# Scores at every fifth product with a gap of sixteen, X sums in two parts, two W2 loads earlier, and the last accumulation in halves

## The chip, the cores and the metric

One Trainium2 chip, all eight cores. Each core runs the same program on its own 2048 tokens of the batch of eight; nothing passes between cores. The metric is the device time of the slowest core in microseconds, as the median over runs.

## The reference

A layer with attention and a gated feed-forward part, both on the same normalized input, on x of shape (8, 2048, 2048):

```python
xn = _layernorm(x)
qf = xn @ Wq.T ; kf = xn @ Wk.T                      # rank 64, the same for all 16 heads
scores = einsum('hr,bir,bjr->bhij', ones, qf, kf)    # so one score matrix serves every head
attn = softmax(scores)
v = xn @ Wv.T                                        # by heads: attn @ v, then @ Wo.T
hidden = silu(xn @ W1.T) * (xn @ W3.T)               # 2048 -> 8192
hidden = fwht(hidden)                                # Walsh-Hadamard over 8192
out = x + attention + hidden @ W2.T
```

## The kernel before

All heads share one score matrix, so attention is A (xn B) with A the 2048 x 2048 softmax and B = Wv.T Wo.T. The Hadamard transform is folded into W2. Each large product is cut in 2 x 2 blocks and done with seven block products in place of eight; sums of blocks are formed by VectorE before, and the results are combined by VectorE and ScalarE after. Everything is bf16 into f32 accumulators.

**Stage 1** (to about 274 us) forms B (line 1063), normalizes x and puts it transposed into `xq` (seven blocks of 8 x 1024 columns; blocks 0 to 3 are X itself, 4, 5, 6 and 1, 2 become sums, two of them in place), and forms qf and kf. The half of B that is wanted later goes through `bs` slots 0 (even columns j) and 1 (odd j) to DRAM (`s_wb`, line 345); its last column goes through `wbl` and `wbh` (lines 349 and 350). Slots 0 and 1 of `bs` lie where block 6 of `xq` comes to lie: the part of it for d = 0 to 3 on slot 0, for d = 4 to 7 on slot 1. `x_sums(6)` and `x_sums(2)` (line 584) therefore wait for all stores from both slots; `wb_sums(7)` (lines 559 to 564) follows them.

**Stage 2** (274 to 504 us) forms U = xn B: 16 groups g of seven products, pos 0 to 6. Counting them by q = 7g + pos gives 112. A product (line 1135) is eight 128 x 128 by 128 x 512 matmuls. Groups 0 to 7 use one half of B's columns, groups 8 to 15 the other, whose seven blocks SyncE loads from `s_wb` during group 7 (line 365), each as soon as product (7, pos) has read the old one. Products 4, 5 and 6 of a group add onto the banks of products 0, 1 and 3, so each waits until that bank has been copied (lines 945 and 948, ScalarE: the copies `r2` of product 0 and `r3` of product 1) or combined (line 670, VectorE). Product 3 of group 0 waits for `xs_done` 20, all X sums.

Between these products TensorE does the sixteen row blocks of the score matrix (line 1099: four matmuls into the other four banks). The list `SCORE` says ahead of which product each comes: 0, 6, 12, 18, 24, 30, 36, 42, 49, 55, 61, 67, 73, 79, 85, 91. VectorE takes the row maximum (line 706), ScalarE two exponentials (line 924), VectorE the sum and reciprocal (lines 630, 635), ScalarE scales the row (line 931); after every second one VectorE forms the block sums of A (lines 643 to 648) and ScalarE stores them (lines 912, 914). Each engine's order is written out by q: maximum and exponentials at the score's q, sum and scaling at q + 4, A sums at q + 6, store at q + 8. A score waits for the exponentials of the one before it.

```python
            for q in range(7 * NG):
                g, pos = divmod(q, 7)
                if q in SCORE:
                    exponent(SCORE.index(q))
                if q - 4 in SCORE:
                    scale_rows(SCORE.index(q - 4))
                if q - 8 in SCORE and SCORE.index(q - 8) % 2 == 1:
                    store_a(SCORE.index(q - 8) // 2)
                if pos == 0:
                    eng.wait_ge(u_full, uf(g, 0))
```

**Stage 3** (504 to 2140 us) does the up and gate products (line 1244), and between them the folds of W2 (line 1193). GpSimd loads raw weights (line 470; 0 and 1 wait for the stores of A, 2 and 3 for the stores of U) and W2 (line 478; the first waits for the last product of stage 2). Its queue is in order: raw 0 to 3, then W2. VectorE's weight sums (line 691) wait for the raw weights and stand ahead of the last combination of stage 2. The first fold comes after the 15th product of the stage.

**Stage 4** (2140 us to the end) does hidden x W2 and A x U in 14 pairs of four 128 x 1024 tiles (line 1271); after each tile VectorE adds it to an accumulator (line 834) and at the last use ScalarE's queue stores it (line 1048).

Of the kernel before, what the change touches and what calls it, by code (L numbers as in the profile page):

```python
# [28 lines left out]
UX = (1, 0, 4, 2, 3, 5, 6)  # L29
UB = (0, 1, 2, 6, 3, 4, 5)  # L30
NG = 16
SCORE = [49 * i // 8 for i in range(16)]

# [79 lines left out]
def build_program():  # L113
# [210 lines left out]
    def adds(n, tt):  # L324
        k, of = divmod(n, 7)
        whole = sum(len(DADD[i]) for i in DPOS)
        return 4 * (k * whole + sum(len(DADD[i]) for i in DPOS[:of])) + (tt + 1) * len(DADD[DPOS[of]])

    with nc.Block() as block:
# [107 lines left out]
        def _(eng):  # L437
# [39 lines left out]
                    eng.wait_ge(fold_full, 2 * (n - 4) + 2)  # L477
                eng.dma_start(out=cols(w2b, n % 4, 2048), in_=w2[n]).then_inc(w2_in[n % 4], 16)

            for n in range(4):  # L480
                load_raw(n)
            n1 = 0
            for u in range(NU):
                for f in folds(u + 2):
                    if f < NB:
                        load_w2(n1)
                        n1 += 1
                n = 2 * (u // 4 + 2) + u % 2
                if u % 4 >= 2 and n < 2 * NP:
                    load_raw(n)  # L490
# [20 lines left out]
        def _(eng):  # L511
# [55 lines left out]
            def x_sums(blk):  # L567
                if blk == 5:
                    xt_evicted(eng)
                    eng.wait_ge(ln_norm, TT)  # L570
                if blk == 4:
                    evicted(eng, ("qk", 1))
                if blk == 6:
                    eng.wait_ge(wb_out[0], 16 * 4)
                    eng.wait_ge(wb_out[1], 16 * 3)
                if blk == 1:
                    evicted(eng, ("qk", 1))
                    eng.wait_ge(xs_done, 4)
                if blk == 2:
                    eng.wait_ge(xs_done, 16)  # L580
                p0, p1, op = {5: (0, 1, ALU.add), 1: (1, 3, ALU.subtract), 4: (0, 3, ALU.add),
                              6: (2, 3, ALU.add), 2: (2, 0, ALU.subtract)}[blk]
                for d in range(0, 8, 2):
                    eng.tensor_tensor(out=xquarter(blk, d), in0=xquarter(p0, d), in1=xquarter(p1, d),  # L584
                                      op=op).then_inc(xs_done, 1)

            def xquarter(i, d):
                return xq[:, i * 8192 + d * 1024:i * 8192 + (d + 2) * 1024]

            evict_wvo(0)  # L590
            evict_wvo(2)
            for g in range(len(TILES)):
# [15 lines left out]
                if g == QK_AT + 1:  # L608
                    x_sums(1)
                    x_sums(4)  # L610
            x_sums(6)
            x_sums(2)
            wb_sums(7)


            def right_sums(v, base, b12, b21, done):
# [81 lines left out]

            for q in range(7 * NG):
                g, pos = divmod(q, 7)  # L700
                if q in SCORE:
                    i = SCORE.index(q)
                    eng.wait_ge(sc_full, 4 * i + 4)
                    if i >= 2:
                        eng.wait_ge(sc_exp, 2 * i - 2)
                    eng.reduce_max(out=negm[:, i % 2:i % 2 + 1], in_=ps[:, 2048:4096], axis=AXX,  # L706
                                   negate=True).then_inc(negm_done, 1)
                if q - 4 in SCORE:
                    softmax_end(SCORE.index(q - 4))
                if q - 6 in SCORE and SCORE.index(q - 6) % 2 == 1:  # L710
                    a_sums(SCORE.index(q - 6) // 2)
# [110 lines left out]

            for n in range(14):
                m = DPOS[n % 7]
                for tt in range(4):
                    eng.wait_ge(pair_full, 4 * n + tt + 1)
                    if tt == 0:
# [10 lines left out]
        def _(eng):  # L838
# [93 lines left out]

            for q in range(7 * NG):
                g, pos = divmod(q, 7)
                if q in SCORE:
                    exponent(SCORE.index(q))
                if q - 4 in SCORE:
                    scale_rows(SCORE.index(q - 4))
                if q - 8 in SCORE and SCORE.index(q - 8) % 2 == 1:
                    store_a(SCORE.index(q - 8) // 2)  # L940
                if pos == 0:
                    eng.wait_ge(u_full, uf(g, 0))
                    if g >= 1:
# [97 lines left out]
            for n in range(14):  # L1041
                m, s = DPOS[n % 7], n // 7
                if m in DLAST:
                    qd = DLAST[m]
                    for tt in range(4):
                        r0 = (qd // 2) * 1024 + s * 512 + tt * 128
                        eng.wait_ge(acc_add, adds(n, tt))
                        eng.dma_start(out=out[r0:r0 + 128, (qd % 2) * 1024:(qd % 2 + 1) * 1024],
                                      in_=acc[qd * 4 + tt][:]).then_inc(o_out[qd], 16)
            for qd in range(4):  # L1050
                eng.wait_ge(o_out[qd], 16 * 8)

        @block.tensor
        def _(eng):
# [48 lines left out]
            def u_product(g, pos):  # L1103
                hf, i = divmod(g, 8)
                if hf == 0 and i == 0:
# [5 lines left out]
                        eng.wait_ge(s1_free[1], s1_tenants[1])  # L1111
                        eng.wait_ge(xs_done, 12)
                    if pos == 3:
                        eng.wait_ge(xs_done, 20)
                if g == 8:
                    eng.wait_ge(wb_in[pos], 16)
                if g >= 1:
# [138 lines left out]
            for n in range(NGRP):  # L1256
# [4 lines left out]
                for tt in range(4):  # L1261
# [4 lines left out]
                            eng.wait_ge(comb, step(NU - 1, "c11"))  # L1266
                    if i == 0 and k >= 1:
                        eng.wait_ge(acc_add, adds(k - 1, tt))
                    for kk in range(8):
                        for c in range(2):  # L1270
                            mm = eng.matmul(ps[:, PAIR[tt] * 1024 + c * 512:PAIR[tt] * 1024 + (c + 1) * 512],  # L1271
# [41 lines left out]
```

## Time and profile before

| | |
|---|---|
| median of 3 runs | 3113.12 us (3113.08 to 3115.17) |
| the profiled execution | 3121.78 us; span of its slowest core, core 0: 3120.2 us |
| spans of cores 0 to 7 | 3120.2, 3117.2, 3114.6, 3104.5, 3113.2, 3108.7, 3110.3, 3101.3 us |
| mean granted TensorE clock | 0.996 to 0.998 of 2.4 GHz |
| busy on core 0 | TensorE 3048.6, VectorE 1400.7, ScalarE 774.4, GpSimd 125.5 us |

All views are of core 0. Matmuls are pipelined: a row's duration includes its drain, so the pace is read from the starts of successive rows, and some matmul records are missing from the counts. PEld are TensorE's weight loads, DVE is VectorE, ACT ScalarE, POOL GpSimd, SP SyncE; a name with q is that engine's queue, where DMAs issue.

### The profile page before, as it was taken

Reading aid. Unit: us, or ns where it says so; the run is one execution under the profiler, and the core shown is the slowest. Engines: PE = TensorE matmul, PEld = TensorE weight load, DVE = VectorE, ACT = ScalarE, POOL = GpSimd, SP = SyncE. Lnnn points to the kernel's source line nnn. Section 1 sums busy time; section 2 is a strip of 40 time slices with the busy share of each in tenths; the row PEclk is TensorE's granted clock in tenths of the full one; section 3 lists DMA queues with packets and bytes.
Section 4 is the critical chain, followed back from the end, with each engine's and each line's share of the span. In section 5 each row is a group of like instructions: output and inputs, shape, how many; then the busy total and the mean of one; then the engine's idle time right before and its main releaser. Section 6 shows DMA issues by size and latency. Waiting matters only on the chain.

```text
span 3120.2 us, 40443 instructions; the slowest of 8 cores (3101.3 to 3120.2 us)
## 1 busy us (share of the span) xinstructions
PE 3048.6 (98%) x14680; PEld 1357.6 (44%) x14976; DVE 1400.7 (45%) x2177; ACT 774.4 (25%) x979; POOL 125.5 (4%) x241
## 2 busy tenths in 40 slices
PE   7998999999999999999999999999999999999999
PEld 3453334444444444444444444444444444444444
DVE  1445665555555555576777777773111200111110
ACT  1353442333333333243343434330000000000000
POOL 3100000000000000000000000000000000000000
PEclk9999999999999999999999999999999999999999
DMA  9992468878787878478777777667999999886761
GB/s 173 203 216 61 168 215 174 169 169 163 169 167 164 174 161 176 110 191 182 204 190 202 192 200 198 190 172 228 300 286 298 288 318 276 265 263 222 257 228 68
DMA packets 320031, 628.18 MB, mean 201 GB/s; under 512 B 73824, under 2 KB 244832, under 8 KB 292576
## 3 DMA queue, kind: packets, MB, share of 16 engines
q1 hardware_dynamic: 183312, 344.02, 35.4%
q0 software_dynamic: 34128, 143.15, 28.7%
q10 hardware_dynamic: 102400, 138.42, 12.9%
q8 instruction: 125, 2.05, 0.3%
q14 instruction: 66, 0.54, 0.1%
HBM read 532.73 MB, written 204.47 MB: 236 GB/s over the span
## 4 chain that ended last, share of the span: by engine, by line
PE 92%; DMA 3%; issue 2%; DVE 2%; POOL 1%; ACT 1%; ACTq 0%; DVEq 0%; POOLq 0%; SPq 0%
PE ps L1244 48%; PE ps L1271 31%; PE ps L1063 6%; PE ps L1135 5%; PE ps L1193 2%; DMA t1b<-s_t 1%; DMA w2b<-w 1%; DVE xq L584 1%; DMA bs<-s_wb 0%; PE ps L1083 0%; PE ps L1167 0%; DMA wvb<-wvb_ 0%; DVE negm L706 0%; POOL wob L439 0%; POOL wvab L450 0%
## 5 line engine op out<-in xcount | busy, mean ns | idle before, releaser
L1244 PE MATMUL ps<-xq,wset 128*128 128x512 bf16 x5000 | 1145.3, 379 | 9.2 <-issue 2.2
L1271 PE MATMUL ps<-db,da 128*128 128x512 bf16 x4390 | 962.4, 379 | 4.7
L1244 PEld LDWEIGHTS ps<-xq,wset 128*128 128x128 bf16 x5120 | 493.9, 98 | 620.9 <-issue 37.9
L1271 PEld LDWEIGHTS ps<-db,da 128*128 128x128 bf16 x4480 | 438.4, 98 | 528.6
L834 DVE TENSOR_TENSOR acc<-acc,ps 128x1024 f32<-128x1024 f32 x96 | 113.4, 1218 | 851.5 <-PE ps L1271 792.5
L1244 PE MATMUL ps<-xq,raw 128*128 128x512 bf16 x2007 | 481.2, 380 | 7.7 <-ACT sil L974 4.0
L1244 PEld LDWEIGHTS ps<-xq,raw 128*128 128x128 bf16 x2048 | 197.3, 98 | 255.3 <-issue 25.1
L1135 PE MATMUL ps<-bs,xq 128*128 128x512 bf16 x877 | 200.3, 386 | 20.8 <-ACT rbuf L945 10.0
L1063 PE MATMUL ps<-wob,wvb 128*128 128x512 bf16 x873 | 196.3, 381 | 4.4 <-DMA wvb<-wvb_ 3.2
L1001 ACT ACTIVATE wst<-ps 128x1024 bf16<-128x1024 f32 x128 | 131.7, 1029 | 129.7 <-PE ps L1193 119.5
L985 ACT ACTIVATE t1ev<-ps 128x1024 bf16<-128x1024 f32 x128 | 123.9, 1022 | 146.5 <-PE ps L1193 146.5
L966 ACT ACTIVATE rbuf<-ps 128x512 f32<-128x512 f32 x128 | 75.6, 590 | 303.7 <-PE ps L1244 284.6
L1135 PEld LDWEIGHTS ps<-bs,xq 128*128 128x128 bf16 x896 | 86.9, 99 | 133.6 <-issue 36.7
L1063 PEld LDWEIGHTS ps<-wob,wvb 128*128 128x128 bf16 x896 | 87.3, 98 | 106.6 <-issue 6.1
L783 DVE TENSOR_TENSOR rbuf<-ps,rbuf 128x512 f32<-128x512 f32 x64 | 44.2, 691 | 192.1 <-PE ps L1244 160.5
L978 ACT ACTIVATE sil<-sil 128x1536 f32<-128x1536 f32 x64 | 95.1, 1486 | 133.0 <-DVE sil L771 130.3
L974 ACT ACTIVATE sil<-ps 128x512 f32<-128x512 f32 x64 | 38.3, 599 | 264.7 <-DVE sil L765 264.7
L470 POOL DMA_DIRECT2D raw<-w x64 | 33.8, 529 | 1563.0 <-PE ps L1244 1224.9
L970 ACT ACTIVATE rbuf<-ps 128x512 f32<-128x512 f32 x128 | 76.9, 601 | 76.4 <-PE ps L1244 66.6
L691 DVE TENSOR_TENSOR wset<-raw 128x2048 bf16<-128x2048 bf16 x64 | 78.1, 1220 | 0.0
L1003 ACT ACTIVATE wsb<-ps 128x512 bf16<-128x512 f32 x128 | 78.0, 609 | 0.0
L696 DVE TENSOR_TENSOR wset<-raw 128x2048 bf16<-128x2048 bf16 x64 | 77.9, 1218 | 0.0
(96 smaller groups left out, 1682.7 us busy)
## 6 DMA issues: line engine op xcount, KB each, us to landing
db<-s_ws SPq DMA_DIRECT2D x70, 2048.0 KB, 12.1
raw<-w POOLq DMA_DIRECT2D x64, 1024.0 KB, 11.2
s_hs<-hid SPq DMA_DIRECT2D x64, 896.0 KB, 6.8
s_ws<-wsb ACTq DMA_DIRECT2D x64, 896.0 KB, 5.6
da<-s_hs SPq DMA_DIRECT2D x56, 1024.0 KB, 14.9
w2b<-w POOLq DMA_DIRECT2D x64, 512.0 KB, 15.3
s_t<-t1ev ACTq DMA_DIRECT2D x64, 512.0 KB, 9.0
t1b<-s_t SPq DMA_DIRECT2D x128, 256.0 KB, 5.8
```

The costliest lines, as they stand in the source:

```text
L691: eng.tensor_tensor(out=o[:, 0:2, :], in0=v[:, 0:3:2, :], in1=v[:, 3:4, :].to_broadcast([128, 2, 1024]), op=ALU.add).then_inc(wsum, 1)
L696: eng.tensor_tensor(out=o[:, 3:5, :], in0=v[:, 2:4, :], in1=v[:, 0:2, :], op=ALU.subtract).then_inc(wsum, 1)
L834: eng.tensor_tensor(out=dst[:], in0=dst[:], in1=buf(PAIR[tt]), op=ALU.add if sign > 0 else ALU.subtract).then_inc(acc_add, 1)
L970: eng.activation(out=cols(rbuf, 1, 512), in_=bank(ubank(u, 1)), func=AF.Copy).then_inc(rcopy, 1)
L978: eng.activation(out=sil[:], in_=sil[:], func=AF.Silu).then_inc(silu_done, 1)
L985: eng.activation(out=blocks(t1ev)[:, 4 * (i % 2) + g:4 * (i % 2) + g + 3:2, :], in_=buf(2 + g).rearrange("p (s x) -> p s x", x=512), func= ...
L1001: eng.activation(out=t[:, h:h + 3:2, :], in_=buf(2 + h).rearrange("p (s x) -> p s x", x=512), func=AF.Copy, scale=float(1.0 / np.sqrt(H))) ...
L1003: eng.activation(out=v[:, base + 6 - h, :], in_=bank(5 + 2 * h), func=AF.Copy, scale=float((2.0 if h else -2.0) / np.sqrt(H))).then_inc(ev ...
L1063: mm = eng.matmul(ps[:, b * 1024 + o * 512:b * 1024 + (o + 1) * 512], lhs, wob[hf][:, k * 1024 + o * 512:k * 1024 + (o + 1) * 512], start= ...
L1135: mm = eng.matmul(bank(xbank(g, pos)), xq[:, c:c + 128], bs[:, (2 + UB[pos]) * 4096 + d * 512:(2 + UB[pos]) * 4096 + (d + 1) * 512], start ...
L1244: mm = eng.matmul(bank(ubank(u, pos)), lhs[:, c * 1024 + d * 128:c * 1024 + (d + 1) * 128], xq[:, XBLK[i] * 8192 + d * 1024 + q * 512:XBLK ...
L1271: mm = eng.matmul(ps[:, PAIR[tt] * 1024 + c * 512:PAIR[tt] * 1024 + (c + 1) * 512], da[slot][:, kk * 512 + tt * 128:kk * 512 + (tt + 1) * ...
```

## The change

- `SCORE` becomes 5, 10, 15, 20, 25, 30, 35, 40, then 56, 61, 66, 71, 76, 81, 86, 91. The row maximum stays at the score's q; exponentials move to q + 2, the sum stays at q + 4, scaling moves to q + 5, A sums to q + 7, the store to q + 9.
- The X sums of blocks 6 and 2 are cut in two parts. `x_sums_high` does d = 4 to 7 and waits for the stores from slot 1 alone. `x_sums_low(c)` does d = 0 to 3 for one half of the token columns, each sum a single instruction of the same 2048 elements per partition; `x_sums_low(0)` comes before `wb_sums(7)` and `x_sums_low(1)` after it. Product 3 of group 0 waits for `xs_done` 18, product 3 of group 4, the first with columns of the other half, for 20.
- GpSimd's queue becomes raw 0, raw 1, W2 0, W2 1, raw 2, raw 3, and then W2 2 and on.
- The last group of stage 4 does each tile's 512-column halves one after the other; VectorE adds and ScalarE's queue stores them by halves.

```diff
-SCORE = [49 * i // 8 for i in range(16)]
+SCORE = [5 + 5 * i + 11 * (i // 8) for i in range(16)]
+ROW_MAX, EXPONENT, ROW_SUM, ROW_SCALE, A_SUMS, A_STORE = 0, 2, 4, 5, 7, 9
...
-            for n in range(4):
+            for n in range(2):
                 load_raw(n)
-            n1 = 0
+            for n in range(2):
+                load_w2(n)
+            for n in range(2, 4):
+                load_raw(n)
+            n1 = 2
...
-                    if f < NB:
+                    if f < NB and f >= n1:
                         load_w2(n1)
...
+            def x_sums_high():
+                eng.wait_ge(wb_out[1], 16 * 3)
+                for d in (4, 6):
+                    eng.tensor_tensor(out=xquarter(6, d), in0=xquarter(2, d), in1=xquarter(3, d),
+                                      op=ALU.add).then_inc(xs_done, 1)
+                for d in (4, 6):
+                    eng.wait_ge(xs_done, 11 + d // 2)
+                    eng.tensor_tensor(out=xquarter(2, d), in0=xquarter(2, d), in1=xquarter(0, d),
+                                      op=ALU.subtract).then_inc(xs_done, 1)
+
+            def x_sums_low(c):
+                xcol = xq[:].rearrange("p (i d t) -> p i d t", i=7, d=8)
+                t = slice(c * 512, (c + 1) * 512)
+                eng.wait_ge(wb_out[0], 16 * 4)
+                eng.tensor_tensor(out=xcol[:, 6, 0:4, t], in0=xcol[:, 2, 0:4, t], in1=xcol[:, 3, 0:4, t],
+                                  op=ALU.add).then_inc(xs_done, 1)
+                eng.wait_ge(xs_done, 17 + 2 * c)
+                eng.tensor_tensor(out=xcol[:, 2, 0:4, t], in0=xcol[:, 2, 0:4, t], in1=xcol[:, 0, 0:4, t],
+                                  op=ALU.subtract).then_inc(xs_done, 1)
...
-            x_sums(6)
-            x_sums(2)
+            x_sums_high()
+            x_sums_low(0)
             wb_sums(7)
+            x_sums_low(1)
...
-                    if pos == 3:
-                        eng.wait_ge(xs_done, 20)
+                    if pos == 3:
+                        eng.wait_ge(xs_done, 18)
+                if g == 4 and pos == 3:
+                    eng.wait_ge(xs_done, 20)
...
+                    if n == NGRP - 1:
+                        for c in range(2):
+                            for kk in range(8):
+                                mm = eng.matmul(bank(2 * PAIR[tt] + c),
+                                                da[slot][:, kk * 512 + tt * 128:kk * 512 + (tt + 1) * 128],
+                                                db[slot][:, kk * 1024 + c * 512:kk * 1024 + (c + 1) * 512],
+                                                start=False, stop=(kk == 7))
+                            mm.then_inc(pair_full, 1)
+                        continue
```

In the three engines' loops over q, the numbers 0, 4, 6 and 8 are replaced by these six names. VectorE's adds and the stores of pair 13 run over c = 0, 1 with 512 columns each.

## Rows read from the trace of the kernel before

**Rows 1.** The page's first part: busy time, share of the span, instructions.

```profile
PE 3048.6 (98%) x14680; PEld 1357.6 (44%) x14976; DVE 1400.7 (45%) x2177; ACT 774.4 (25%) x979; POOL 125.5 (4%) x241
```

**Rows 2.** Busy time by stretch: length, PE, PEld, DVE, ACT, POOL; clock, DMA share, GB/s.

```profile
274.00:377.20 103.20, 92.63 (x422) 39.07 (x431) 72.12 (x112) 47.81 (x63) 0.00 (x0) 0.97 0.33 116
377.20:409.90 32.70, 25.08 (x110) 10.24 (x112) 18.27 (x27) 11.74 (x16) 0.00 (x0) 0.95 0.89 292
409.90:503.70 93.80, 90.75 (x412) 39.41 (x420) 61.99 (x103) 37.12 (x51) 1.06 (x2) 0.98 0.60 173
```

**Rows 3.** TensorE's timeline at stage 2's start: start, duration, what, count [idle before, releaser].

```profile
274.01 0.61 PE L1099 MATMUL ps<-kf,qf 64*128 64x512 bf16 x4
...
282.10 1.89 PE L1135 MATMUL ps<-bs,xq 128*128 128x512 bf16 x8 [2.20 <-DVE xq L584]
290.14 5.61 PE L1135 MATMUL ps<-bs,xq 128*128 128x512 bf16 x16 [6.15 <-ACT rbuf L945]
295.69 0.61 PE L1099 MATMUL ps<-kf,qf 64*128 64x512 bf16 x4
...
306.69 0.60 PE L1099 MATMUL ps<-kf,qf 64*128 64x512 bf16 x4
```

**Rows 4.** Timelines of VectorE and ScalarE in the same stretch.

```profile
272.59 9.37 DVE L584 TENSOR_TENSOR xq<-xq 128x2048 bf16<-128x2048 bf16 x8 [4.00 <-DMA s_wb<-bs]
...
283.55 2.29 DVE L706 TENSOR_REDUCE negm<-ps 128x1 f32<-128x2048 f32 x1
...
285.91 1.28 ACT L924 ACT_TABLE_LOAD   x1 [10.71 <-DVE negm L706]
```

**Rows 5.** TensorE in a stretch after its wait: length, busy, clock, DMA share, GB/s.

```profile
290.00:294.00 4.00, 3.86 (x10) 0.50 0.00 0
```

**Rows 6.** TensorE's timeline in the rest of stage 2.

```profile
335.78 5.34 PE L1135 MATMUL ps<-bs,xq 128*128 128x512 bf16 x24 [1.19 <-DVE usb L670]
...
386.92 5.01 PE L1135 MATMUL ps<-bs,xq 128*128 128x512 bf16 x16 [2.90 <-ACT rbuf L945]
...
409.88 10.48 PE L1135 MATMUL ps<-bs,xq 128*128 128x512 bf16 x40 [2.71 <-DMA bs<-s_wb]
...
473.72 29.51 PE L1135 MATMUL ps<-bs,xq 128*128 128x512 bf16 x133 [0.45 <-ACT rbuf L945]
```

**Rows 7.** SyncE's queue, the chain, and the DMA queue table of 384 to 409.6 us.

```profile
378.93 15.77 SPq L365 DMA_DIRECT2D bs<-s_wb  x7
...
394.38 15.25 DMA bs<-s_wb
...
q10 hardware_dynamic: 1171, 2.08, 21.4%
```

**Rows 8.** Groups of VectorE instructions in stage 2: busy us, mean ns | idle before.

```profile
L706 DVE TENSOR_REDUCE negm<-ps 128x1 f32<-128x2048 f32 x16 | 36.6, 2285 | 2.3 <-PE ps L1099 2.3
...
L670 DVE TENSOR_TENSOR usb<-ps,rbuf 128x512 bf16<-128x512 f32 x16 | 11.0, 687 | 7.1 <-PE ps L1135 7.1
...
L617 DVE TENSOR_TENSOR usb<-usb 128x1024 bf16<-128x1024 bf16 x15 | 10.4, 693 | 1.6
...
L647 DVE TENSOR_TENSOR abuf<-abuf 128x1024 bf16<-128x1024 bf16 x8 | 5.5, 692 | 0.8
```

**Rows 9.** End of stage 2: ScalarE's store, raw weight loads, their landing, VectorE's first weight sum.

```profile
481.49 0.38 ACTq L912 DMA_DIRECT2D s_as<-abuf  x1
...
L470 POOL DMA_DIRECT2D raw<-w x2: 527/536/544, 488.9 to 489.5; - x2
...
DMA to landing us min/median/max: 11.7/14.5/17.4
...
502.29 1.22 DVE L691 TENSOR_TENSOR wset<-raw 128x2048 bf16<-128x2048 bf16 x1
```

**Rows 10.** TensorE's timeline at the first fold.

```profile
533.55 1.07 PE L1193 MATMUL ps<-w2b,cH 64*64 64x512 bf16 x8 [3.73 <-DMA w2b<-w]
```

**Rows 11.** VectorE's last instruction.

```profile
3115.78 1.22 DVE L834 TENSOR_TENSOR acc<-acc,ps 128x1024 f32<-128x1024 f32 x1 [2.23 <-PE ps L1271]
```

More of the change, by code:

```diff
@@ L572, in x_sums @@
                     evicted(eng, ("qk", 1))
-                if blk == 6:
-                    eng.wait_ge(wb_out[0], 16 * 4)
-                    eng.wait_ge(wb_out[1], 16 * 3)
                 if blk == 1:
@@ L578, in x_sums @@
                     eng.wait_ge(xs_done, 4)
[L579 to L582, printed above, removed]
+                p0, p1, op = {5: (0, 1, ALU.add), 1: (1, 3, ALU.subtract), 4: (0, 3, ALU.add)}[blk]
                 for d in range(0, 8, 2):
@@ L700, in _ @@
                 g, pos = divmod(q, 7)
-                if q in SCORE:
-                    i = SCORE.index(q)
+                if q - ROW_MAX in SCORE:
+                    i = SCORE.index(q - ROW_MAX)
                     eng.wait_ge(sc_full, 4 * i + 4)
@@ L707, in _ @@
                                    negate=True).then_inc(negm_done, 1)
[L708 to L711, printed above, removed]
+                if q - ROW_SUM in SCORE:
+                    softmax_end(SCORE.index(q - ROW_SUM))
+                if q - A_SUMS in SCORE and SCORE.index(q - A_SUMS) % 2 == 1:
+                    a_sums(SCORE.index(q - A_SUMS) // 2)
                 u_combine(g, pos)
@@ L824, in _ @@
                 m = DPOS[n % 7]
+                if n == 13:
+                    eng.wait_ge(acc_add, adds(n - 1, 3))
+                    (qd, _), = DADD[m]
+                    for tt in range(4):
+                        for c in range(2):
+                            eng.wait_ge(pair_full, 4 * n + 2 * tt + c + 1)
+                            dst = acc[qd * 4 + tt][:, c * 512:(c + 1) * 512]
+                            eng.tensor_tensor(out=dst, in0=dst, in1=bank(2 * PAIR[tt] + c),
+                                              op=ALU.subtract).then_inc(acc_add, 1)
+                    break
                 for tt in range(4):
@@ L934, in _ @@
                 g, pos = divmod(q, 7)
[L935 to L940, printed above, removed]
+                if q - EXPONENT in SCORE:
+                    exponent(SCORE.index(q - EXPONENT))
+                if q - ROW_SCALE in SCORE:
+                    scale_rows(SCORE.index(q - ROW_SCALE))
+                if q - A_STORE in SCORE and SCORE.index(q - A_STORE) % 2 == 1:
+                    store_a(SCORE.index(q - A_STORE) // 2)
                 if pos == 0:
@@ L1046, in _ @@
                         r0 = (qd // 2) * 1024 + s * 512 + tt * 128
+                        if n == 13:
+                            for c in range(2):
+                                eng.wait_ge(acc_add, adds(n - 1, 3) + 2 * tt + c + 1)
+                                eng.dma_start(out=out[r0:r0 + 128, c * 512:(c + 1) * 512],
+                                              in_=acc[qd * 4 + tt][:, c * 512:(c + 1) * 512]).then_inc(o_out[qd], 16)
+                            continue
                         eng.wait_ge(acc_add, adds(n, tt))
@@ L1050, in _ @@
             for qd in range(4):
-                eng.wait_ge(o_out[qd], 16 * 8)
+                eng.wait_ge(o_out[qd], 16 * (12 if qd == DLAST[DPOS[6]] else 8))
         @block.tensor
@@ L1268, in _ @@
                         eng.wait_ge(acc_add, adds(k - 1, tt))
+                    if n == NGRP - 1:
+                        for c in range(2):
+                            for kk in range(8):
[4 more added lines that the diff above has]
+                            mm.then_inc(pair_full, 1)
+                        continue
                     for kk in range(8):
```

## The prediction, made before the change was run

> **What bounds the kernel.** I read the table of busy times first: TensorE is busy for 3048.6 of 3120.2 us [rows 1], so only its 72 us of idleness, and stretches at half clock, can be won. Then the windows by stage [rows 2]: the change touches the second stage (112 products, numbered q = 7g + pos, of 8 matmuls each, with 16 scores between them), from 274.0 to 503.7 us. There TensorE is idle for 10.6, 7.6 and 3.0 us in three stretches. The timeline of TensorE in that stage [rows 3, 6] says where, and the reader should take each start time against the products between. Seventeen products without a score take 29.51 us [rows 6], so a product takes 1.73 us; six products and a score take 306.69 - 295.69 = 11.00 us [rows 3], so a score costs 0.64 us. Last, the queues and transfers [rows 7, 9, 10] for what is late once TensorE no longer is.
>
> The profiled execution took 3121.8 us, 1.6 above its slowest span; the median of the unprofiled runs is 3113.1, so 8.7 below. The sum is made against the profile, then carried over.
>
> **Start of the stage: -10.8 us.** Before, score 0 comes first (274.01). The fourth product waits 2.20 us for the X sums (pieces of the left operand), then product 4 waits 6.15 us for ScalarE's copy of product 0 [rows 3]. The second wait has three parts: VectorE does eight X sums from 272.59 (they waited for the store of the odd and even B slots) and five sums of the last B column, only then the row maximum at 283.55 [rows 4]; ScalarE then loads its Exp table at 285.91 and does two exponentials ahead of the copy [rows 4]. After the idle time the clock is at 0.50, its lower level of 1.2 GHz [rows 5], and the two products from 290.14 take 5.55 us instead of 3.45: 2.1 us more. From the starts: 2.3 + 6.4 + 2.1 = 10.8.
>
> After: no score before q=5. The four sums on the high half need only the odd slots, stored long before, so they run in the 4.00 us in which VectorE now waits for 272.59 [rows 4]; with 1.15 us each (9.37 / 8) the two low sums for the first columns end at about 275.5, before product 3 at 274.0 + 3 x 1.73 = 279.2. The five B sums follow (277.3), then the other two low sums (279.5). Those are wanted by product 31, some 50 us later, but their place matters: product 2 ends at 279.2 and its combination is behind them on VectorE, 0.3 us late, wanted at q=7. The copies of products 0 and 1 have nothing in front of them on ScalarE. Score 0 at 282.7 gives a maximum by 285.8, table and exponentials to 289.3, the copy for q=7 to 289.9; product 11, which wants it, starts at 294. The same chain is there, with 4 us of margin. The last B store leaves at 277.3 and is waited for by the combination of product 3 at 281: about level, wanted at 285. So I take nothing for it.
>
> **The cadence of five: -2.0 and -2.0 us.** Before, TensorE waits 1.19 and about 0.45 us in the first half, and the same again in the second, of which one of each is shown [rows 6]; with 0.16 us of restart each that is 2.0 and 2.0. The 1.19 is a combination behind a row maximum (2.28 us) and five attention sums (0.69 each, 3.2 back to back) [rows 8]; the 0.45 is the copy of a first product behind two exponentials. After, the attention sums are at score+7, two products behind one row maximum and three ahead of the next, and the exponentials at score+2. The tightest deadline is the combination of the fourth product, wanted two products later (3.45 us). With attention sums at q=17 it ends 4.6 us after that product's start, wanted at 5.2 or later. The other 15 places have 0.7 to 3 us of room by the same count. Each score also waits for the exponentials of the last; they end within 7 us, the next score is 9.3 us on. VectorE's work per five products: about 4.2 us for a score (2.28, some 0.3 of small ones, half of 3.2) and 5 x 0.72 for the products ((62.0 busy in the third window less 26 for its scores and weight sums) / 50) = 7.8 of 9.3 us. It fits, at 84%. Bounds: 0 and 1.35 us at each of 14 places.
>
> **Where the second half's blocks come in: +0.6 us.** Seven 1 MB blocks leave from 378.93, each when its old one has been read; the last lands at 394.38 + 15.25 = 409.63, and product 62 starts then [rows 6, 7]: 32.7 us after product 49 started at 377.2. TensorE's own work in between is 13 products and two scores, 23.7 us. The transfers set the end: the 2.90 us wait at 386.92 (again behind exponentials) and the half clock after it are swallowed by it. So removing the score at 49 and its wait gives nothing; products 58 to 62 wait for DMA that much longer. The attention store of pair 3 now leaves at product 49 and not after its exponentials, some 6 us earlier; ScalarE's queue took 21% of the engines' time beside the blocks [rows 7], and 3 us more of sharing at 21% is 0.6. Bounds: -2 (the store is out of the way sooner) and +3. After 409.88 five products take 10.41 us, 1.8 too long, at half clock [rows 6]: I leave that as it is.
>
> Here the Trainium skill speaks against the change: "TensorE: Matmul & The Clock Gate", section "HAM oscillation — how this bites in real kernels", says that short bursts between DMA waits lose the full clock again and again. What that gives here is the second rival; the sum does not use it.
>
> So product 49 starts 12.8 us of waits sooner, less a score (0.64) that has moved behind product 62 and is paid there. 12.8 - 0.6 + 2.0 = 14.2 us by the end of the stage. (12.8 is 10.8 + 2.0, and it is also 103.2 us of window less 49 products and 9 scores.)
>
> **The next stage's first weights: +2.0 us.** The last score stays at q=91. Before, its attention sums run at q=97 and the store issues at 481.49; raw weights 0 wait for that store and issue at 488.9, the first landing 11.7 us later at 500.6; its sums run at 502.29 [rows 9], so there were 1.7 us to spare. After, the sums are at q=98, behind the combination and four sums of the group closed at q=97 (0.69 [rows 8], then 0.69 and three smaller): by the same durations they end at 484.9, 3.4 us later against TensorE. Weights land at 504.0, their sum ends at 505.2, and the stage's first product starts 2.0 us late instead of 0.5. That is +1.5 here; cores whose load is slower lose the full 3.4, and with a longer idle time the clock too. I take 2.0, bounds 0.5 and 5.
>
> **The W2 loads ahead of raw 2 and 3: -5.2 us in the profile.** The first fold waits 3.73 us for W2 [rows 10], at the end of a queue of two raw and four W2 loads behind the last store of the stage. After, W2 0 and 1 issue when product 111 is done, some 8 us earlier and with no raw load between: one raw load is about 6 us of queue (17.4 and 11.7 us to landing, issued 0.5 apart [rows 9]), so they land about 15 us before 533. The fold and products behind it took 1.5 us more at half clock (the same row: 1.07 us for 8 small matmuls). 3.73 + 1.5 = 5.2. Raw 2 and 3 land later by two W2 loads, about 5 us, and are wanted 20 us after that. An execution without the wait gains nothing; bounds 0 and 5.2, and since the unprofiled runs are 8.7 us shorter I take 3 for them.
>
> **The end: -1.1 us.** The last VectorE add of 1.22 us [rows 11] becomes one of 512 columns, 0.69 by the combinations of that shape [rows 8]: -0.5. The last store is half as large; 256 KB at the 292 GB/s of the second window [rows 2] would take 0.9 us, and less where nothing else moves: -0.6. TensorE's matmuls only change order, at no price: consecutive ones into one bank are what every product does.
>
> **Sum.** Profile: -14.2 + 2.0 - 5.2 - 1.1 = -18.5, so 3103.3. Unprofiled: -14.2 + 2.0 - 3.0 - 1.1 = -16.3, so 3096.8, rounded 3097.
>
> **Rivals.** (1) As forecast: 0.56; its own range 3092 to 3102. (2) The clock stays down in the second half. For it: products 58 to 62 will be bursts of 1.73 us between waits of about 2.4 us, and the clock fell after 2.90 and 2.7 us of idleness before. Against: blocks land about 4.1 us apart and a product at half clock takes 3.45, so until product 62 it costs nothing; afterwards each 2 us at half clock cost 1. With 8 us of it, +4: 3101. Chance 0.11. (3) The weights come late enough that the clock falls as well, 3.4 + 1.5: +3 to +5, 3101. Chance 0.12. (4) The gain is larger: W2's whole 5.2 is there without profiling, and the blocks land 2 us sooner: 3092. Chance 0.12. (5) The other side: VectorE doesn't keep the cadence. It decides from 1.5 us of additional work or queueing per score (9.3 - 7.8). Then combinations arrive late as at 335.78, and the copies as at 473.72, with restarts 1.97 us at each of 14 scores: +27.6, so 3124. For it: 84% load in order, with deadlines of 3.45 us. Against: the order above, place by place. Chance 0.04. (6) The start does not change: the sums in the new order still end after 279.2, or the chain through the table load holds up the copy for q=7, with 4 us of margin: +10.8, 3108. Chance 0.05.
>
> **Numbers.** A measurement here tells 0.2%, 6.2 us, from no change: faster is below 3106.9, slower above 3119.3. Faster are (1) to (4) and a little of (6): 0.90 less 0.02 for sums of mishaps; same 0.07; slower 0.05. The range for 8 in 10 takes (4), (1), (2) and (3): 3089 to 3104.
>
> **What the profile after would show.** Right: no TensorE wait above 1 us from 274 to product 49, which starts near 364; product 62 about 33 us after it, with three or four DMA waits of 2 to 3 us; a first product of the next stage waiting for its weight sum about 2 us; no W2 wait; a last add of 0.69 us. Wrong: waits for combinations (L670) or copies (L945) behind every second score, a wait of product 3 for X sums, a clock of 0.50 for longer than 4 us after the blocks, or a gap at the next stage's start of over 3 us.

## The result and the profile after

The changed kernel takes 3101.6 us (median of 6 runs, five of them between 3100.8 and 3101.7), the kernel before 3113.7 (median of 6 on the same chip). The ratio is 0.996 [0.9946, 0.9974]: 12.1 us faster. That lies in the range; the forecast was 16.3. In each of the two sets one run took longer, by about 270 and 600 us, the second with the cores of one die at a lower clock; such runs are left out here and below. The profiled executions differ by more, 3121.8 against 3101.7, because the one of before lies 8 us above its median. Its cores 0 and 1 also wait near 1387 and 1448 us, far behind the places that the change touches; on core 0:

```profile
1447.58 1.56 PE L1244 MATMUL ps<-xq,raw 128*128 128x512 bf16 x4 [3.95 <-ACT sil L974]
```

The page's first part, as in [rows 1]:

```profile
PE 3062.3 (99%) x14976; PEld 1356.5 (44%) x14976; DVE 1401.4 (45%) x2181; ACT 775.0 (25%) x979; POOL 125.5 (4%) x241
```

The count of matmuls shows that some records are missing in the trace of before, so the two busy times can't be subtracted. The stretches can. The second stage by windows on the slowest core, core 3, which answer to [rows 2] (columns as there):

```profile
273.90:363.60 89.70, 89.70 (x425) 38.60 (x424) 68.68 (x109) 48.06 (x63) 0.00 (x0) 1.00 0.39 134
363.60:401.30 37.70, 25.98 (x113) 10.11 (x111) 16.25 (x25) 9.86 (x15) 0.00 (x0) 0.95 0.96 286
401.30:494.80 93.50, 90.35 (x424) 39.24 (x425) 63.86 (x105) 39.16 (x52) 2.12 (x4) 1.00 0.54 159
```

The first window has lost its 10.6 us of idleness and 2.9 us of busy time, a score (0.6) and half clock (2.3): 103.2 has become 89.7, and TensorE is busy without a gap. The second has grown from 32.7 to 37.7 with the same matmuls in it. The third is where it was, 93.8 and 93.5, at a clock of 1.00 instead of 0.98. TensorE's timeline, beside [rows 3, 6]:

```profile
273.90 8.80 PE L1173 MATMUL ps<-bs,xq 128*128 128x512 bf16 x40
282.63 0.61 PE L1135 MATMUL ps<-kf,qf 64*128 64x512 bf16 x4
...
348.10 27.80 PE L1173 MATMUL ps<-bs,xq 128*128 128x512 bf16 x128
375.83 0.60 PE L1135 MATMUL ps<-kf,qf 64*128 64x512 bf16 x4
...
377.60 1.89 PE L1173 MATMUL ps<-bs,xq 128*128 128x512 bf16 x8 [1.16 <-DMA bs<-s_wb]
381.71 2.96 PE L1173 MATMUL ps<-bs,xq 128*128 128x512 bf16 x8 [2.23 <-DMA bs<-s_wb]
...
393.47 1.89 PE L1173 MATMUL ps<-bs,xq 128*128 128x512 bf16 x8 [2.23 <-DMA bs<-s_wb]
...
397.07 1.89 PE L1173 MATMUL ps<-bs,xq 128*128 128x512 bf16 x8 [1.18 <-DMA bs<-s_wb]
401.36 7.07 PE L1173 MATMUL ps<-bs,xq 128*128 128x512 bf16 x32 [2.40 <-DVE usb L697]
...
494.82 3.42 PE L1282 MATMUL ps<-xq,wset 128*128 128x512 bf16 x8 [3.10 <-DVE wset L711]
...
522.49 0.63 PE L1231 MATMUL ps<-w2b,cH 64*64 64x512 bf16 x8
```

The reader should see four things: products 0 to 4 without a break and no wait until product 56 (1.16 us, for a block); a row of products of 1.9 us with waits for blocks between them; a wait of 3.10 for the next stage's first weights, with eight matmuls at the lower clock behind it (3.42 us); and a first fold of 0.63 us with no wait for W2, where [rows 10] had 3.73 and 1.07. The wait of 2.40 at product 62 is put down to a combination, but the last block is what it fits: issued by 365.63 + 10.66 and 25.1 us under way (below), it is there at 401.4.

One core doesn't decide a question of a few us, so I took the same marks on all eight, in us, medians (lowest to highest):

```
                                       before                after                 change  forecast
stage 2's start to first block issue   105.2 (104.3-106.0)   91.7 (91.73-91.74)    -13.5   -13.4
first block issue to product 62         30.7 (27.9-30.9)     34.5 (33.7-35.7)       +3.8    +0.6
product 62 to stage 3's start           92.6 (92.2-93.9)     92.7 (91.4-93.7)       +0.2    +0.6
stage 2's start to stage 3's start     229.1 (224.4-230.0)  218.8 (216.9-220.9)    -10.3   -12.2
stage 3's start to end of span        2607.9 (2604.0-2616.5) 2604.2 (2603.2-2605.3)  -3.7    -4.1
```

(The first two forecasts are those of the prediction with the marks set at the first block's issue, which comes 1.8 us behind product 49's start before and 2.0 after. The last is 3.0 + 1.1. Medians of parts do not add up to the median of the whole.) One line is off by much, the second. The queues in that stretch on core 3, beside [rows 7]:

```profile
364.51 0.38 ACTq L942 DMA_DIRECT2D s_as<-abuf  x1
364.91 0.53 ACTq L944 DMA_DIRECT2D s_as<-asb  x1
...
365.63 10.66 SPq L366 DMA_DIRECT2D bs<-s_wb  x7
```

The attention store of pair 3 leaves about 1 us ahead of the first block. The line of the seven blocks' landing, before (core 0) and after:

```profile
DMA to landing us min/median/max: 6.1/11.1/15.3
```

```profile
DMA to landing us min/median/max: 11.7/18.3/25.1
```

The blocks took 6.1, 11.1 and 15.3 us to land before (least, median, most), and take 11.7, 18.3 and 25.1 now. The queue table of 366 to 371 us (packets, MB, share of the engines' time) says why:

```profile
q10 hardware_dynamic: 733, 1.47, 107.9%
```

That is ScalarE's queue, the store, alone. For 5 us no packet of a block is on record. On the eight cores the first packet of a block starts 4.8 to 6.3 us behind the first block's issue; before the change it was 0.9 to 2.3 us. The store's packets run from 365.4 to 372.7 us, and from 371.0 on those of the blocks stand between them.

### The profile page after: what moved, and what is told of

Its sections match the earlier page's. It is cut to its first block, busy times and chain, and to the rows that moved or that the text cites. A ratio compares the mean times of both kernels' runs of the same rounds, so it can differ in the third digit from the quotient of the medians.

```text
span 3100.2 us, 40759 instructions; the slowest of 8 cores (3092.6 to 3100.2 us)
## 1 busy us (share of the span) xinstructions
PE 3062.3 (99%) x14976; PEld 1356.5 (44%) x14976; DVE 1401.4 (45%) x2181; ACT 775.0 (25%) x979; POOL 125.5 (4%) x241
## 3 DMA queue, kind: packets, MB, share of 16 engines
q0 software_dynamic: 34128, 143.15, 28.6%
## 4 chain that ended last, share of the span: by engine, by line
PE 96%; DMA 2%; issue 1%; POOL 1%; DVE 0%; ACT 0%; ACTq 0%; DVEq 0%; POOLq 0%; SPq 0%
PE ps L1282 50%; PE ps L1318 31%; PE ps L1099 6%; PE ps L1173 5%; PE ps L1231 2%; DMA s_ws<-usb 1%; PE ps L1119 0%; PE ps L1310 0%; PE ps L1205 0%; DMA raw<-w 0%; DMA wvb<-wvb_ 0%; DMA t1b<-s_t 0%; POOL wob L440 0%; POOL wvab L451 0%; PE ps L1135 0%
## 5 line engine op out<-in xcount | busy, mean ns | idle before, releaser
L1282 PE MATMUL ps<-xq,wset 128*128 128x512 bf16 x5120 | 1157.9, 380 | 3.5 <-DVE wset L711 3.1
L1318 PEld LDWEIGHTS ps<-db,da 128*128 128x128 bf16 x4416 | 432.1, 98 | 521.0
L996 ACT ACTIVATE rbuf<-ps 128x512 f32<-128x512 f32 x128 | 75.6, 591 | 306.5 <-PE ps L1282 293.2
## 6 DMA issues: line engine op xcount, KB each, us to landing
db<-s_ws SPq DMA_DIRECT2D x70, 2048.0 KB, 12.1
```

Of the source, the lines that this page charges most:

```text
L1282: mm = eng.matmul(bank(ubank(u, pos)), lhs[:, c * 1024 + d * 128:c * 1024 + (d + 1) * 128], xq[:, XBLK[i] * 8192 + d * 1024 + q * 512:XBLK ...
```

## The experiments

Each ratio is to runs of the kernel before on the same chip, in the same series. Marks are medians of eight cores. "Window" is the time from first block issue to product 62.

**Is it the store's place in the queue?** Pair 3's store alone moved behind product 57, when all seven blocks have been issued:

```
-                if q - A_STORE in SCORE and SCORE.index(q - A_STORE) % 2 == 1:
-                    store_a(SCORE.index(q - A_STORE) // 2)
+                for j in range(8):
+                    if q == SCORE[2 * j + 1] + A_STORE + (8 if j == 3 else 0):
+                        store_a(j)
```

> The fourth pair's store of A (pair 3) leaves at product 57, behind all seven block loads, instead of at product 49, ahead of the first. Theory A: a transfer that is queued ahead of the blocks moves whole before them, so its 1.84 MB cost the window some 4 us. Then the first to the last block load takes as before the change or less: from the first block's issue to the start of product 62 about 30 us instead of 34 to 36, and the time falls by 3 to 5 us. Theory B: all transfers in the window share the engines whatever their order (the prediction's 21%), and the window is longer because nothing else moves it: then 34 to 36 us stay and the time moves by less than 1 us. Either way the combination of product 61 may wait for the store of group 6, which no longer has the A store ahead of it.

The window fell from 34.5 to 29.1 us (27.3 to 29.9), below even the 30.7 of before, and stage 2 from 218.8 to 213.6. Runs of 3095.0, 3095.2 and 3100.5 us, ratio 0.9937 [0.9916, 0.9959]. Core 0's queues, the landing of its seven blocks, and the queue table of 366 to 371 us, where the blocks now go first:

```profile
365.57 10.66 SPq L366 DMA_DIRECT2D bs<-s_wb  x7
...
378.43 0.38 ACTq L942 DMA_DIRECT2D s_as<-abuf  x1
...
381.07 6.33 ACTq L920 DMA_DIRECT2D s_ws<-usb  x1
```

```profile
DMA to landing us min/median/max: 5.7/12.5/18.0
```

```profile
q1 hardware_dynamic: 173, 1.29, 82.2%
...
q10 hardware_dynamic: 6, 0.01, 0.3%
```

Once both queues move they take turns. From 378 to 383 us:

```profile
q1 hardware_dynamic: 188, 1.32, 85.6%
q10 hardware_dynamic: 188, 0.19, 10.8%
```

The counts are even, but a block's packet holds 8 KB and one of ScalarE's queue here 1 KB. So that queue moved 0.18 to 0.19 MB in 5 us, about a tenth of the engines, until the last block was in. What moved in it was the store of U issued at 367.45, which took 26.7 us to land; pair 3's store stood behind it in the same queue, and no engine waited for it. The last line of the queues is a side effect: behind the blocks the issue of a store on ScalarE took 6.33 us instead of the usual 0.4.

The same from the other side: the scores of the first half four products earlier, so that the store is done before the blocks leave.

```
-SCORE = [5 + 5 * i + 11 * (i // 8) for i in range(16)]
+SCORE = [1 + 5 * i + 15 * (i // 8) for i in range(16)]
```

> The changed kernel with the first eight scores four products earlier (1, 6, ... 36; the second eight stay). Pair 3's store leaves at product 45 and has moved when the blocks are asked for. Theory A (what is queued first moves first): from the first block's issue to product 62 about 28 to 30 us instead of 34 to 36, the same as with the store put behind the blocks, and 4 to 5 us in the time. Theory B (the late store itself was harmful for another reason, such as the stores of U behind it): 34 us stays. Start of the stage: the maximum of score 0 comes after the last X sums at about 280, the copies of products 0 and 1 are done before the exponentials; no wait above 1 us.

The window is 30.3 us (29.4 to 30.9), and the stretch before it 92.5 instead of 91.7. Stage 2 took 215.2, 3.6 less than the changed kernel; time 3096.6 to 3107.6, ratio 0.9948 [0.9929, 0.9968]. Two edits that have in common only that the store isn't just ahead of the blocks give the 4 to 5 us back. The other runs fall in line. Where the store leaves just ahead of the blocks (the changed kernel, twice, and five of the variants here and below) the window's median is 34.1 to 35.3 us and the first packet of a block starts 4.9 to 5.8 us behind its issue; where it doesn't (the kernel before and, here and below, the variants with the store moved, with the scores as before, at every fourth product, or four earlier) the two are 28.6 to 31.1 us and 1.0 to 1.5.

**Does the pause of sixteen pay?** Without it:

```
-SCORE = [5 + 5 * i + 11 * (i // 8) for i in range(16)]
+SCORE = [5 + 5 * i for i in range(16)]
```

> Scores at 5, 10, ... 80, no gap where the blocks come in. Theory A: TensorE waits for the blocks there anyway, so a score at 45, 50, 55 and 60 costs nothing by itself and one more is hidden (-0.6 us); but the store of the pair ending at 50 goes out at 59 and the exponentials at 57 and the A sums at 57 wait for the store of pair 3, which crawls behind the blocks, so score 60 waits for exponentials at the end of the window and everything behind it: 2 to 6 us lost there. The stage's last store leaves ten products earlier, so the first product of stage 3 waits 0.5 us only: -2 us. Sum between -1 and +4 against the changed kernel. Theory B (the pause is what keeps VectorE and ScalarE off the path): worse by 5 us or more, with waits for copies and combinations between products 49 and 56.

The window is 34.7 us, as with the pause, though it holds three scores instead of two: TensorE has slack there. I had expected 2 to 6 us lost at the window's end, and -1 to +4 in all; it is -2.2 for the stage, outside that. Stage 2 is 216.6 against 218.8, and the next weights are no longer late (a wait of 0.5 us), as the last score, sums and store are long done. Times of 3098.4 to 3104.4, ratio 0.9953 [0.9939, 0.9968]. The pause gains nothing.

**Are the last sums what delays the next stage's weights?** Pair 7's sums one product and its store two earlier:

```
+                    if q == SCORE[2 * j + 1] + A_SUMS - (j == 7):
...
+                    if q == SCORE[2 * j + 1] + A_STORE - 2 * (j == 7):
```

> The last A sums run at product 97 instead of 98, and their store at 98 instead of 100: ahead of the combination and the group's four sums. Theory A: the wait of stage 3's first product is the raw weights' load, which waits for this store; 2.6 to 3.4 us earlier, the wait of 1.1 to 3.3 us over the cores falls to 0.5, and the time by 2 us. Theory B: the weights' transfer is slow for itself (up to 14 us on some cores) and the wait stays on those; less than 1 us in the time.

The wait of the stage's first product went from 1.1 to 3.3 us (eight cores) to 0.5 to 0.7, stage 2 from 218.8 to 216.8; 3098.1 and 3100.6 us, ratio 0.995 [0.993, 0.997].

**Both moves together**, twice:

```
+                    if q == SCORE[2 * j + 1] + A_STORE + {3: 8, 7: -2}.get(j, 0):
```

> Both edits. Theory A: they add up, 5 to 7 us below the changed kernel, so about 3095. If the first is nothing (theory B), 2 us.

> Pair 3's store behind the blocks and the last A sums one product earlier, once more, beside the changed kernel: 28 to 30 us of window, 0.5 us of wait, and 5 to 7 us below it.

Stage 2 took 211.9 and 211.4 us, 7.0 and 7.4 less than the changed kernel's 218.8; the two moves alone gave 5.2 and 2.0. Medians 3094.1 and 3094.7 us, ratios 0.994 [0.9922, 0.9957] and 0.9945 [0.9929, 0.9961]: the shortest version of all, some 7 to 10 us below the changed kernel. The latter, run again unchanged beside the second:

> The changed kernel once more, beside the others of this call: 34 to 36 us of window, 1 to 3 us of wait at stage 3, some 12 us below the kernel before.

Ratio 0.9971 [0.9958, 0.9983], median 3104.9 us; start, window, stage 2 and the rest were 91.7, 34.5, 219.1 and 2605.0 us. So the figures of stage 2 repeat within 0.3 us, the last one within 0.8.

**What of the start is the scores and what the X sums?** First the scores in their old places, with the X sums split as in the change:

```
-SCORE = [5 + 5 * i + 11 * (i // 8) for i in range(16)]
-ROW_MAX, EXPONENT, ROW_SUM, ROW_SCALE, A_SUMS, A_STORE = 0, 2, 4, 5, 7, 9
+SCORE = [49 * i // 8 for i in range(16)]
+ROW_MAX, EXPONENT, ROW_SUM, ROW_SCALE, A_SUMS, A_STORE = 0, 0, 4, 4, 6, 8
```

> The changed kernel with the score list and the places of the softmax work of the kernel before. Theory: the score places are most of the start's gain. Score 0 is back ahead of product 0; its maximum now comes after the eight X sums at about 280, so exponentials end near 285.5 and product 4 waits some 4.5 us instead of 6.2, with the half clock behind it; the waits of 1.2 and 0.45 us come back, two of each. First block issue 98 to 101 us after the stage's start (91.7 changed, 104.9 before); from there to product 62 the 28 to 31 us of before, since pair 3's store leaves later again. Rival: the X sums alone made the start's gain, then 93 to 95 us to the first block issue.

The first stretch took 101.1 us: 4.1 of the 13.5 come from the sums, 9.4 from the scores' places. The wait for the copy is still there (core 6):

```profile
289.30 5.30 PE L1173 MATMUL ps<-bs,xq 128*128 128x512 bf16 x16 [4.61 <-ACT rbuf L975]
```

Times of 3113.4 to 3118.9 us beside a kernel before of 3117 and more, ratio 0.9958 [0.9906, 1.0011]: by time alone nothing is told, by the ledger it is. Then the reverse, new scores with all X sums behind all stores and ahead of the B sums:

```
+            eng.wait_ge(wb_out[0], 16 * 4)
             x_sums_high()
             x_sums_low(0)
+            x_sums_low(1)
             wb_sums(7)
-            x_sums_low(1)
...
-                        eng.wait_ge(xs_done, 18)
+                        eng.wait_ge(xs_done, 20)
```

> The changed kernel with the X sums waiting for all stores, all of them ahead of the last column's B sums, and product 3 waiting for all. Theory: product 3 waits under 1 us for them, then the B sums end 283.5, their store lands at 287.6, and the combination of product 3, wanted at 285, holds product 6 by 3 us: 95 us to the first block issue instead of 91.7. Rival: the split is worth nothing once no score comes first: 92 us.

The first stretch took 96.7 us (95.5 to 98.1), 5.0 more than in the change. TensorE's and VectorE's lines of core 0:

```profile
284.54 6.17 PE L1174 MATMUL ps<-bs,xq 128*128 128x512 bf16 x15 [3.54 <-DVE xq L606]
```

```profile
289.71 0.69 DVE L691 TENSOR_TENSOR usb<-ps,rbuf 128x512 bf16<-128x512 f32 x1 [3.42 <-DMA s_wb<-wbh]
```

The 3 to 3.6 us fell on product 3 and not on product 6, where I had expected it: the sums began only at 274.5 and ended at 284.0. Most of the rest of the 5.0 is half clock behind that wait (0.50 from 284 to 287 us on core 0), which fell on seven cores. The time, 3112.5 to 3120.5 us, tells nothing either (0.9955 [0.9903, 1.0007]).

**How near is VectorE to its limit?** Scores four products apart, a fifth less time for each:

```
-SCORE = [5 + 5 * i + 11 * (i // 8) for i in range(16)]
+SCORE = [5 + 4 * i + 19 * (i // 8) for i in range(16)]
```

> Scores at 5, 9, ... 33 and 56, 60, ... 84. VectorE then has about 7.1 us of work in 7.55 (94% instead of 84%) and each score comes 7.5 us after the last. Theory (the prediction's count): still no wait above 1.5 us and 0 to 3 us in sum, so the first block issue stays between 91.7 and 95 us after the start. Rival (VectorE is the bound close by): waits for combinations or copies at most scores, over 5 us in sum by the first block issue. Pair 3's store leaves seven products earlier, at 42, and has moved before the blocks are asked for: 28 to 30 us from there to product 62 if the order of transfers is what matters. The last store leaves at 93: 0.5 us of wait at stage 3.

The first stretch grew by 7.7 us, to 99.4 (98.2 to 99.6), and stage 2 to 228.8, all that the change had gained. I had expected 0 to 3. The window, with pair 3's store gone seven products earlier, was 29.8 us (28.4 to 30.5), as expected. The time is that of a single run, 3122.97 us, where the kernel before took 3117 and more. TensorE, VectorE and ScalarE on core 5:

```profile
318.42 0.61 PE L1135 MATMUL ps<-kf,qf 64*128 64x512 bf16 x4 [1.28 <-ACT abuf L954]
...
337.25 0.61 PE L1135 MATMUL ps<-kf,qf 64*128 64x512 bf16 x4 [2.31 <-ACT abuf L954]
```

```profile
307.01 0.68 DVE L663 TENSOR_TENSOR asb<-abuf 128x1024 bf16<-128x1024 bf16 x1
...
310.82 2.28 DVE L726 TENSOR_REDUCE negm<-ps 128x1 f32<-128x2048 f32 x1
```

```profile
315.98 1.11 ACT L954 ACTIVATE abuf<-ps,negm 128x1024 bf16<-128x1024 f32 x1
```

The score itself waits, for the exponentials of the last one, since both use the same banks. The chain from score to row maximum (behind the attention sums on VectorE) to exponentials (in ScalarE's order) is longer than four products, 7.5 us, and shorter than five, 9.3. By VectorE's work alone, 4.2 us and four times 0.72, the cadence would have fitted.

**The W2 loads** back behind raw 2 and 3 (`n1 = 0`, four raw loads first):

> The changed kernel with the four raw weight loads ahead of all W2 loads. Theory: the first fold waits 0 to 4 us again by core, up to 1.5 more at half clock; 1 to 4 us in the time of the slowest core. The stage before it is unchanged. Rival: W2's order is worth nothing without the long queue: below 1 us.

The waits for W2 are back on all eight cores, 0.5 to 5.0 us; the changed kernel has none. Core 2's first fold:

```profile
523.15 1.07 PE L1227 MATMUL ps<-w2b,cH 64*64 64x512 bf16 x8 [4.97 <-DMA w2b<-w]
```

From stage 3's start to its fifth fold took 76.2 us (74.3 to 78.7) against 71.8 in the changed kernel: 4.4, not the 3 that I had put. The stretch to the end of the span, 2609.2 against 2604.2, doesn't measure it: the two variants on the start of the stage, whose W2 loads are as changed, took 2609.5 and 2609.2 over it, by waits behind 1370 us, and 71.8 to the fifth fold. The time, 3110.8 to 3119.8 and once 3148.6, ratio 0.9973 [0.9936, 1.001], is again too wide on that chip.

**The tail** back in whole adds and stores:

> The changed kernel with the last pair added and stored by 1024 columns. Theory: from the last matmul's tile to the end of the span 1.1 us more (0.5 for the add, 0.6 for the store); by the traces so far, last add's start to the end 4.4 before and 3.7 after, 0.7. The rest unchanged.

```profile
3094.69 1.22 DVE L854 TENSOR_TENSOR acc<-acc,ps 128x1024 f32<-128x1024 f32 x1 [2.23 <-PE ps L1293]
```

From this add's start to the end of the span (3099.1) is 4.41 us. In the changed kernel it is 3.73, from 3096.47:

```profile
3096.47 0.69 DVE L852 TENSOR_TENSOR acc<-acc,ps 128x512 f32<-128x512 f32 x1 [1.04 <-PE ps L1310]
```

So the halves are worth 0.7 us. The time, 3101.9 to 3102.2 us in three runs and 3118.3 in one (0.9957 [0.9885, 1.003]), can't tell that.

## Where the prediction was right and where it was wrong

**Start of the stage, and the cadence (-12.8 with both): right.** 105.2 to 91.7 us is -13.5, where the steps gave 12.8 and the score that moves out, 0.64. Product 49 started at 363.64, forecast "near 364". The steps inside it held as well: the low X sums ended at 275.6 and 279.8 us (forecast 275.5 and 279.5), and the chain through the table load kept its margin, though the last B store was not quite level. VectorE, ScalarE (core 0 for this one) in that stretch, beside [rows 4]:

```profile
268.48 2.35 DVE L592 TENSOR_TENSOR xq<-xq 128x2048 bf16<-128x2048 bf16 x2
...
274.43 1.23 DVE L606 TENSOR_TENSOR xq<-xq 128x2048 bf16<-128x2048 bf16 x1
...
278.57 1.23 DVE L606 TENSOR_TENSOR xq<-xq 128x2048 bf16<-128x2048 bf16 x1
...
282.21 0.69 DVE L690 TENSOR_TENSOR usb<-ps,rbuf 128x512 bf16<-128x512 f32 x1 [1.81 <-DMA s_wb<-wbh]
```

```profile
286.93 1.28 ACT L954 ACT_TABLE_LOAD   x1 [1.53 <-DVE negm L726]
...
290.42 0.59 ACT L975 ACTIVATE rbuf<-ps 128x512 f32<-128x512 f32 x1
```

The combination of product 3 waited 1.81 us for the store's landing, and TensorE not at all, as "wanted at 285" has it. The copy for q=7 ran at 290.42 us and was wanted at about 295 on that core.

**The window where the blocks come in (+0.6): wrong, +3.8.** The step that failed is "3 us more of sharing at 21% is 0.6". From [rows 7] I took the share of ScalarE's queue beside the blocks for something that a store has in any case. It was the share of a queue that takes turns with the blocks, a packet of 2 KB for one of 8 KB (400 to 405 us before: 177 packets and 0.33 MB against 173 and 1.25 MB). A store that is queued 1 us ahead of them costs something else: 1.47 of its 1.84 MB moved from 366 to 371 us, and the blocks' first packets came about 4 us later than without it. That +3 stood among the bounds doesn't mend it; the measured value is beyond them. The two experiments with the store elsewhere show the place, from both sides; the sum with 3.8 in place of 0.6 would have been 3100.

The Trainium skill, "DMA: Bandwidth & Descriptors", section "Queues, rings and completion order", has each engine go in turn between the queue rows that have work, a packet at a time. The even counts of the trace fit that where both queues move: 188 packets of each in the table of 378 to 383 us. For the start it is the measurement that decides: the table of 366 to 371 us shows no packet of the blocks, though the first was issued at 365.63. What held their first turn back is open.

**Half clock after the blocks ("I leave that as it is"): wrong on the cores that had it.** Before, the clock was low behind product 62 on cores 0 and 1 alone ([rows 6] show core 0's five products of 10.41 us); on core 3, for one, it was 1.00 from 409 to 417 us. After, it was 1.00 there on all eight, which is 1.7 us to the good on those two cores and nothing on the others. From product 62 to stage 3's start the median went from 92.6 to 92.7 us. A score came in (+0.64), the waits of the cadence went (-2.0) and the weights came 1.9 later: +0.5 was to be expected, and it is +0.2. The second rival, a clock that stays down, didn't come. Rows of TensorE on core 3 (length, busy, clock, DMA share, GB/s):

```profile
382.00:384.00 2.00, 2.00 (x7) 0.59 1.00 310
384.00:386.00 2.00, 1.36 (x5) 0.55 0.95 295
386.00:390.00 4.00, 2.06 (x11) 1.00 0.97 292
...
401.00:404.00 3.00, 2.64 (x13) 1.00 0.38 125
494.80:497.50 2.70, 2.68 (x7) 0.54 0.95 157
```

It fell once in the row of waits, for some 4 us in which the next block was waited for in any case. The other seven cores had the same once in that row, for 3 to 7 us.

**The next stage's first weights (+2.0): right in the middle.** The wait of its first product is 1.1 to 3.3 us on the eight cores, median 2.4, against a median of 0.5 before: +1.9. The slowest core has 3.10 and then half clock, which is the third rival (forecast +3 to +5) on the core that set the time. Moving the last sums brought the median of the wait back to 0.5, the value of the term. The wait of the weight sum for the load stands in VectorE's line, beside [rows 9]:

```profile
493.34 1.23 DVE L711 TENSOR_TENSOR wset<-raw 128x2048 bf16<-128x2048 bf16 x1 [2.49 <-DMA raw<-w]
```

**W2 (-5.2 in the profile, -3 without): the mechanism was right.** No wait remains. From stage 3's start to its fifth fold the median core took 75.6 us before and 71.8 after, and 76.2 with the loads in their old order: 3.7 to 4.4 us. On core 0 it is 77.0 and 71.8, the 5.2 of the forecast. The discount to 3 rests on the profile of before being 8.7 us long, and that is not W2: its cores 0 and 1 took 7.2 and 5.6 us more than the median from the fifth fold to the end, with waits at 1387 and about 1448 us. Six of the eight cores waited for W2, for 1.64 to 3.94 us.

**The end (-1.1): 0.7.** The add gave its half, the store less than the 0.6.

**VectorE keeps the cadence: right in its outcome, and the margin was put in the wrong place.** No combination or copy is waited for between 274 and product 56. But "it decides from 1.5 us of additional work" counts throughput, and the scores at every fourth product showed the chain through the exponentials to be the tighter limit.

**The sum.** Forecast -16.3, measured -12.1. By the ledger (stage 2 and what follows it) it is -14.0: +3.2 against the forecast in the window, -0.1 at the start, +0.4 from stage 3 on, and what subtracting medians leaves for product 62 to stage 3, -1.2, of which the core-by-core median shows -0.4. From stage 3 on, W2 gave 3.7 where 3.0 was put, and the rest 0.5 where 1.1 was put. Two cores have half clock after the wait for weights (core 3: 3.42 us for eight matmuls that take 1.9). The 1.9 us between the ledger and the time have no proof; core 3, which set the time of this execution, lies above the medians by 1.3 us in the window (35.7) and by 0.7 in the wait for weights. The time fell in the range in spite of the missed step, since 3.2 us is small beside the 15 of the range.

## What to carry to other kernels

When work is moved in time, look at what its transfers will be queued ahead of: one bulk store issued a microsecond before a batch of urgent loads delayed them by some 4 us here, while behind them it cost nothing that could be seen. A share of bandwidth read from a profile holds for the order in which that profile's transfers were issued and for the sizes of their packets, not for others. And when stages of a softmax are spread between matmuls, count the longest chain from one use of a bank to the next beside the engine's sum of work: nine microseconds were enough here, seven and a half were not.

## What the runs showed of the hardware that was not expected

A store of 1.84 MB had the 16 engines nearly alone (1.47 MB in 5 us, 107.9% of their time) while SyncE issued the first four of seven loads of 1 MB. From 368.6 us on, 3 us after the first load's issue, its rate fell from 403 to 176 GB/s, though no packet of a load is on record before 371.0. Why the first turn of the loads came so late isn't settled: packet sizes and queues were not varied. After that the two queues went packet by packet, 188 against 188 in 5 us, so that a queue of 1 KB packets got 0.19 MB beside 1.32 MB in 8 KB packets. An issue on ScalarE took 4.94 us in the kernel before (core 0), 6.33 us with the store behind the blocks (core 0) and 10.02 us without the pause (core 2), each time with three of its stores and the blocks still on the way, and mostly about 0.4 elsewhere.

The clock fell to its lower level during a row of bursts with waits of about 2 us, and was back at 1.00 while the same pattern went on. The length of a wait didn't tell what came after it: at stage 3's start the changed kernel's core 0 waited 3.32 us and kept 1.00, core 3 waited 3.10 and core 4 2.04, and both had some 3 us of half clock behind it.
